# A post-norm decoder layer with routed experts: residuals and weighted expert rows summed by TensorE, logits from composed weights, PSUM divided anew

**Profile.** One profiled execution on the slowest core, in us unless ns is written; L12 is line 12 of the kernel. 1 busy time (PEld: TensorE's weight loads), 2 busy tenths in 40 slices (PEclk: granted clock), 3 DMA queues, 4 the chain that ended last, 5 costly groups with the idle time before them and its releaser, 6 DMA issues.

```text
span 284.1 us, 4297 instructions
## 1 busy us (share of the span) xinstructions
PE 178.3 (63%) x1286; PEld 99.1 (35%) x1288; DVE 184.8 (65%) x427; ACT 172.3 (61%) x629; POOL 143.9 (51%) x160
## 2 busy tenths in 40 slices
PE   3644237296777587778787877776121899999000
PEld 3332115142232242323233324223121788888000
DVE  5799779589989499898788686774351122222053
ACT  2754124878899499899969978995020153342053
POOL 1798785959379566651362233300605024546453
PEclk9995555759999889999799987989855799999855
DMA  4433347930168645234101100000101511000142
GB/s 120 125 103 49 90 114 213 262 84 1 31 135 231 188 121 150 75 59 96 53 19 30 47 13 25 3 0 2 37 0 40 149 45 32 25 29 32 47 126 74
DMA packets 44158, 21.87 MB, mean 77 GB/s; under 512 B 19402, under 2 KB 41040, under 8 KB 44136
## 3 DMA queue, kind: packets, MB, share of 16 engines
q1 hardware_dynamic: 42552, 19.30, 26.3%
q0 software_dynamic: 1152, 2.11, 2.2%
q10 hardware_dynamic: 432, 0.20, 0.3%
HBM read 9.78 MB, written 5.79 MB: 55 GB/s over the span
## 4 chain that ended last, share of the span: by engine, by line
PE 19%; issue 10%; ACT 7%; POOL 6%; DVE 5%; DMA 4%; SPq 0%; POOLq 0%; ACTq 0%; DVEq 0%
ACT cE L1048 6%; PE cS L942 3%; PE oC L833 3%; PE gB L942 3%; POOL xs_d L683 3%; PE oC L958 3%; PE gB L958 2%; PE cS L819 2%; DMA cE<-xs_d 1%; PE cS L933 1%; POOL cV L669 1%; DMA cE<-yg_d 1%; DMA xs_d<-x,slot 1%; DMA yg_d<-ys,row_of 1%; DVE xT_sb L1330 1%
## 5 line engine op out<-in xcount | busy, mean ns | idle before, releaser
L1048 ACT ACTIVATE cE<-cS,cmx 128x256 f32<-128x256 f32 x256 | 119.3, 541 | 17.8 <-DVE cmx L1258 14.7
L1258 DVE TENSOR_REDUCE cmx<-cS 128x2 f32<-128x512 f32 x128 | 82.6, 682 | 18.2 <-PE cS L819 17.5
L819 PE MATMUL cS<-cQ,cK 128*128 128x256 bf16 x256 | 52.4, 302 | 32.4 <-ACT cE L1048 26.4
L1048 ACT ACTIVATION_READ_ACCUMULATOR cE<-cS,cmx 128x1 f32 x256 | 70.1, 274 | 0.0
L833 PE MATMUL oC<-cE,cV 128*32 128x256 f32 x512 | 43.3, 431 | 3.5 <-POOL cV L669 2.9
L819 PEld LDWEIGHTS cS<-cQ,cK 128*128 128x128 bf16 x256 | 17.9, 103 | 73.4 <-ACT cE L1048 64.6
L496 POOL TENSOR_TENSOR prod<-sP,qkv 128x1024 f32<-128x1024 f32 x14 | 34.6, 2482 | 8.0 <-ACT sP L1034 7.3
L744 POOL DMA_INDIRECT yg_d<-ys,row_of x20 | 19.4, 972 | 29.7 <-DVE ys L1315 27.0
L488 POOL TENSOR_TENSOR prod<-qkv 128x1024 f32<-128x1024 f32 x12 | 28.6, 2404 | 8.2 <-ACT qkv L1028 8.2
L683 POOL DMA_INDIRECT xs_d<-x,slot x16 | 16.1, 1007 | 25.0 <-DVE slot L1175 21.3
L669 POOL TENSOR_TENSOR cV<-vOne,crec 128x72 f32<-128x72 f32 x32 | 9.5, 322 | 33.3 <-DVE crec L1183 33.3
(11 more groups left out here) (135 smaller groups left out, 314.4 us busy)
## 6 DMA issues: line engine op xcount, KB each, us to landing
cK<-parts SPq DMA_DIRECT2D x64, 64.0 KB
fc<-c_fc SPq DMA_DIRECT2D x8, 256.0 KB, 4.3
pj<-c_proj SPq DMA_DIRECT2D x8, 256.0 KB, 3.7
cQ<-parts SPq DMA_DIRECT2D x29, 64.0 KB, 2.1
xs_d<-zrow SPq DMA_DIRECT2D x4, 322.5 KB, 4.6
cE<-xs_d SPq DMA_DIRECT2D x8, 129.0 KB
cT_sb<-ctxT SPq DMA_DIRECT2D x4, 256.0 KB, 4.0
yg_d<-zrow SPq DMA_DIRECT2D x4, 256.0 KB, 3.1
```

The lines of the kernel that those rows point to most:

```text
L819: last = mm(cS[n % BANKS][:, hf * S:(hf + 1) * S], cK[:, b % 2, j % 2, x, lt * P:(lt + 1) * P], cQ[:, b % 2, x, :], start=True, stop=True)
L1048: ins = A(cE[:, g % 2, h, :], cS[n % BANKS][:, hf * S:(hf + 1) * S], ACT.Exp, bias=cmx[:, g % 2, hf, j:j + 1], accum_out=csum[:, g % 2, h: ...
L1258: V.tensor_reduce(out=cmx[:, g % 2, :, j], in_=cS[n % BANKS][:, :].rearrange("p (a t) -> p a t", a=2), axis=AX.X, op=ALU.max, negate=True) ...
```

**Timings so far.**

| | before |
|---|---|
| time, median of 3 | 284.34 us (282.15 to 284.6) |
| profiled execution: its own time / its span | 285.87 us / 284.1 us |
| busy PE / DVE / ACT / POOL | 178.3 / 184.8 / 172.3 / 143.9 us |
| first and last start of an exponential of the scores | 46.7 us, 194.0 us |
| mean granted TensorE clock | 0.84 of full speed |

**Computes.**

```python
x = _layernorm(x + _L0_attn_ref(x, Wq, Wk, Wv, Wo, bo))           # self-attention over the 16 heads' view
x = _layernorm(x + _L0_xattn_ref(x, ctx, ctx, Wq, Wk, Wv, Wo))    # softmax over the QUERIES, then divided by its row sum
x = _layernorm(x + _L0_ffn_ref(x, w_g, c_fc, c_proj))             # routed experts
...
logits = xt @ w_g;  top_v, top_i = jax.lax.top_k(logits, TOP_K)   # probs: softmax over the two
exp_rank = cumsum(one_hot(top_i)) - 1                             # first choices first; kept if rank < cap
h = gelu(einsum('ecd,edf->ecf', exp_batches, c_fc));  exp_out = einsum('ecf,efd->ecd', h, c_proj)
out = cb_weight.reshape(T, N_EXP * cap) @ exp_out.reshape(N_EXP * cap, d)
```

**Modification.** Both residuals become terms of a sum in PSUM: the input is added by a product of its transpose with the identity, the bias by a product with a row of ones, and the norm reads the bank itself. The logits stand in eight more columns of the cross-attention projection: the router's weights are centred, composed with the output projection once (W1, W2), and the division by the standard deviation is put on the difference of the two best logits. General banks go from three to two, score banks from four to five. VectorE applies every norm (N6, C6). The tail's steps are entries of the tables. After the experts, TensorE sums residual and weighted rows, with the weights as diagonal matrices that ScalarE builds before the experts; rows lie in HBM so that transfers carry more contiguous bytes. The order of the steps in all tables differs too (left out below, but for the ends).

```diff
-    GENERAL = 3
-    BANKS = 4
+    GENERAL = 2
+    BANKS = 5
-    TAIL = ("C1", "C2", "C4", "C5", "C9", "C10", "R", "R2")
-    WARM = 10
+    WARM = 5
+    HOLD = 22
-    COPIES_BY_ACT = ("C1", "C10", "C4", "C9", "N4", "N9")
+    COPIES_BY_ACT = ("C1", "C4", "N4", "N9", "W1", "W2")
...
     DVE_STEPS = {
...
+        ("C6", 2, 0), ("C2", 3, 0), ("R", 3, 0), ("C5", 3, 0), ("R2", 3, 0), ("C6", 3, 0)],
...
+            if kind == "N5":
+                return [(ln_done[0], QT * (b + 1))]
+            if kind == "C5":
+                return [(ln_done[1], QT * (b + 1)), (log_done, b + 1)]
...
+        def gather(eng, g):
...
+            n = TOPK * GT
+            eng.dma_start(yg[:, g * n:(g + 1) * n, :].rearrange("p r d -> p (r d)"),
+                          yg_d.rearrange("(p g r) d -> g p (r d)", p=P, g=GROUPS)[g]).then_inc(gath[g], 16)
...
             for e in range(0, E, 2):
...
+                rows_ = xs_d[e * CAP:(e + 2) * CAP, :].rearrange("(s r) d -> s r d", s=2)
+                sp.dma_start(xs[:, e // 2, 0:4, :].rearrange("p (s c) d -> p s (c d)", s=2),
+                             rows_[:, 0:MAIN, :].rearrange("s (p c) d -> p s (c d)", c=2)).then_inc(xs_in[e // 2], 16)
+                sp.dma_start(xs[:, e // 2, 4, :], rows_[:, MAIN:CAP, :]).then_inc(xs_in[e // 2], 16)
...
             def scatter(b):
                 pool.wait_ge(slot_done, b + 1)
+                pool.wait_ge(ln_done[1], QT * (b + 1))
...
+                    elif k in ("N5", "C5"):
+                        power("NC".index(k[0]), b)
...
+                if kind == "W1":
+                    nc.tensor.transpose(g[:, 0:P], cwo[:, 0:D], ident)
+                    last = mm(g[:, P:P + E], centre[:, :], wg[:, :], start=True, stop=True)
+                elif kind == "W2":
+                    last = mm(g[:, 0:E], cwo_rows[:, :], resid[:, D:D + E], start=True, stop=True)
...
+                elif kind == "N5":
+                    for q in range(QT):
+                        mm(g[:, q * D:(q + 1) * D], xT_sb[:, b, q * P:(q + 1) * P], ident, start=(q == 0), stop=False,
+                           skip_group_check=True)
+                        mm(g[:, q * D:(q + 1) * D], row1[:, :], bo[0:1, :], start=False, stop=False,
+                           skip_group_check=True)
+                    pe.wait_ge(at_done[0], b + 1)
+                    for q in range(QT):
+                        last = mm(g[:, q * D:(q + 1) * D], aT[:, a, q * P:(q + 1) * P], woT[:, :], start=False,
+                                  stop=True, skip_group_check=True)
+                elif kind == "C5":
+                    W = D + E
+                    for q in range(QT):
+                        mm(g[:, q * W:(q + 1) * W], x1T[:, b, q * P:(q + 1) * P], resid[:, :], start=(q == 0), stop=False,
+                           skip_group_check=True)
+                    pe.wait_ge(at_done[1], b + 1)
+                    for q in range(QT):
+                        last = mm(g[:, q * W:(q + 1) * W], aT[:, a, q * P:(q + 1) * P], cwo[:, :], start=False,
+                                  stop=True, skip_group_check=True)
...
+            def residual(t):
+                mm(sum_of(t), ident, x2[:, t, 0:D], start=True, stop=False, skip_group_check=True)
+            def weighted(g):
+                pe.wait_ge(gath[g], 16)
+                for t in range(g * GT, (g + 1) * GT):
+                    for k in range(TOPK):
+                        last = mm(sum_of(t), dg[:, k, t, :], yg[:, (g * TOPK + k) * GT + t % GT, :], start=False,
+                                  stop=(k == TOPK - 1), skip_group_check=True)
+                last.then_inc(f_sum, 1)
...
+            for e in range(E - 2):
+                rows_transposed(e + 2)
+                up(e + 1)
                 down(e)
+            down(E - 2)
+            up(E - 1)
...
+            for t in range(2):
+                residual(t)
+            down(E - 1)
+            for _ in range(HOLD):
+                mm(cS[2][:, 0:D], ident, ident, start=True, stop=True)
...
+            for t in range(2, TT):
+                residual(t)
+            for g in range(GROUPS):
+                weighted(g)
...
+            for k in range(TOPK):
+                for t in range(TT):
+                    ins = A(dg[:, k, t, :], ident, ACT.Identity, scale=w[:, k, t:t + 1])
...
             def choose(b):
-                dve.wait_ge(log_done, b + 1)
+                await_use(dve, "C5", b)
+                W = D + E
+                logits = [bank("C5", b)[:, q * W + D:(q + 1) * W] for q in range(QT)]
                 for t in tiles:
-                    ins = V.max(top[:, t, :], logits[:, t, :])
+                    ins = V.max(top[:, t, :], logits[t % QT])
...
             def layer_norm(a, b):
-                dve.wait_ge(pre_done[a], b + 1)
+                await_use(dve, "NC"[a] + "5", b)
                 for q in range(QT):
-                    V.bn_stats(stats[:, a, q, :], pre[:, a, q, :]).then_inc(st_done[a], 1)
+                    V.bn_stats(stats[:, a, q, :], sum_in(a, b, q)).then_inc(st_done[a], 1)
...
+            link(V.tensor_tensor(out=dz[:, :], in0=top[:, :, 1], in1=top[:, :, 0], op=ALU.subtract))
+            V.tensor_tensor(out=dz[:, :], in0=dz[:, :], in1=rstd[:, 1].rearrange("p b q -> p (b q)"), op=ALU.mult
+                            ).then_inc(dz_done, 1)
...
             for g in range(GROUPS):
-                for t in tiles:
-                    ins = V.scalar_tensor_tensor(out=res[:, t, :], in0=yg[:, TT + t, :], scalar=w[:, 1, t:t + 1],
-                                                 in1=res[:, t, :], op0=ALU.mult, op1=ALU.add)
-                flink(ins)
                 for t in tiles:
-                    ins = V.bn_stats(fstats[:, t, :], res[:, t, :])
+                    ins = V.bn_stats(fstats[:, t, :], sum_of(t))
```

More of the change, by code:

```diff
@@ L74, in decoder_layer @@
     NONE = 4 * T
+    GT_ROWS = TOPK * TT
     RW = D + 1
@@ L80, in decoder_layer @@
     CV = HD + 1
-    TAIL = ("C1", "C2", "C4", "C5", "C9", "C10", "R", "R2")
-    WARM = 10
-    LAG = 2
+    WARM = 5
+    HOLD = 22
     GROUPS = 4
     GT = TT // GROUPS
-    COPIES_BY_ACT = ("C1", "C10", "C4", "C9", "N4", "N9")
-    APPLY_BY_DVE = {(0, 0), (1, B - 1)}
+    COPIES_BY_ACT = ("C1", "C4", "N4", "N9", "W1", "W2")
     PRODUCT_ON_DVE = {("qk", 0, 0), ("qk", 0, 1), ("pv", 0, 2), ("qk", 1, 0), ("qk", 1, 1), ("pv", 1, 2)}
     PE_STEPS = {
[24 rows of a table removed]
[23 rows of a table added]
     }
     DVE_STEPS = {
[15 rows of a table removed]
[17 rows of a table added]
     }
     ACT_STEPS = {
[11 rows of a table removed]
[11 rows of a table added]
     }
     POOL_STEPS = {
[11 rows of a table removed]
[10 rows of a table added]
     }
     SP_STEPS = {
[9 rows of a table removed]
[9 rows of a table added]
     }
-    last_norm = [(k, B - 1, 0) for k in TAIL]
     def steps_of(table):
-        return [x for unit in sorted(table) for x in table[unit]] + last_norm
+        return [x for unit in sorted(table) for x in table[unit]]
     for table in (PE_STEPS, DVE_STEPS, ACT_STEPS, POOL_STEPS, SP_STEPS):
@@ L192, in decoder_layer @@
             assert mine == sorted(mine), kind
-    use_list = [x for x in steps_of(PE_STEPS) if x[0] in ("A", "ck", "cv", "R") or (x[0][0] in "NC" and x[0] != "C1")]
+    use_list = [x for x in steps_of(PE_STEPS) if x[0] in ("A", "ck", "cv", "R", "W1", "W2") or (x[0][0] in "NC" and x[0] != "C1")]
     use_no = {x: n for n, x in enumerate(use_list)}
@@ L239, in decoder_layer @@
         aT = sb("aT", [P, 2, S])
-        pre = sb("pre", [P, 2, QT, D])
         stats = sb("stats", [P, 2, QT, 6])
-        mv = sb("mv", [P, 2, QT, 2])
-        vare = sb("vare", [P, 2, QT])
+        mv = sb("mv", [P, 2, B, QT, 2])
+        vare = sb("vare", [P, 2, B, QT])
         half = sb("half", [P, 2])
-        rstd = sb("rstd", [P, 2, QT])
+        rstd = sb("rstd", [P, 2, B, QT])
         x1 = sb("x1", [P, B, QT, D])
-        x1T = sb("x1T", [P, S])
+        x1T = sb("x1T", [P, B, S])
         x2 = sb("x2", [P, TT, RW])
-        x2T = sb("x2T", [P, S])
-        ident = sb("ident", [P, P])
+        resid = sb("resid", [P, D + E])
+        ident = resid[:, 0:P]
+        centre = sb("centre", [P, P])
+        cwo_rows = sb("cwo_rows", [P, D])
+        row1 = sb("row1", [1, P])
         minus = sb("minus", [P, P], BF16)
-        logits = sb("logits", [P, TT, E])
         top = sb("top", [P, TT, 8])
@@ L306, in decoder_layer, with sum_of @@
         h_banks, y_banks = [cS[2], cS[3], gB[0], gB[1]], [(cS + gB)[-1 if GENERAL > 2 else 4], oC]
+        def sum_of(t):
+            return (cS + gB + [oC])[t][:, 0:D]
         a_scr = nc.dram_tensor("a_scr", (B, HEADS, S, HD), F32, kind="Internal").ap()
@@ L319, in decoder_layer @@
         c_in = [sem(f"c_in{b}") for b in range(B)]
-        res_in = [sem(f"res_in{b}") for b in range(B)]
+        bo_in = sem("bo_in")
         cw_in = sem("cw_in")
@@ L325, in decoder_layer @@
         cchain = sem("cchain")
```

(251 more changed lines are left out.)

96 lines of the change are left out of this document (27 added, 69 removed), and 139 rows, old and new, of tables (ACT_STEPS, DVE_STEPS, PE_STEPS, POOL_STEPS).

**Outcome.** The edit saved 7.4% of the run time.

The changed kernel takes 263.06 us (median of 4, 261.44 to 263.48) against 283.97 us before in the same comparison: a ratio of 0.926, 95% interval 0.9216 to 0.9304. That is 21 us less, one microsecond beyond the range that was given.

What follows compares the result with a forecast made beforehand. ScalarE was taken to bound the kernel between 46.7 and 194 us. Score stage, last batch, final sums and experts gave 284.3 - 4 - 4 - 3.5 - 1 = 272 us, range 264 to 281.

Steps and rivals of the forecast that it cites:

- the waits in the stage of the scores: Score stage: with copies leaving ScalarE and a fifth score bank cutting its waits before exponentials, about 4 us saved together.
- the fifth score bank: Score stage: TensorE runs one unit further ahead, taking some 2.5 of 12.2 us of waiting; 1 us given back.
- the copies that leave ScalarE: Score stage: copies of the transposed second norm and of the logits leave ScalarE, 1.5 and 1.0 us, all on the path.
- The strongest way to slower: Score stage: TensorE stands behind two held general banks, exponentials starve; 2 us more at each of eight norms, ending at 288 us.
- The last batch after the scores: After the scores: choice runs beside earlier scatters; 11.9 us falls to 6 to 7 us behind them, 4 us counted saved.
- The final sums: Kernel's end: TensorE's diagonal products replace weighing and adding; 9.9 us falls to about 6.5 us, 3.5 us saved.
- The experts: Experts: wider loads and the earlier scatters of the last experts were put at 1 us saved.

**Why the prediction was too cautious.**

**What made the kernel faster.** The main cause is the stage of the scores, from the first to the last start of an exponential, which went from 147.3 to 131.1 us: 16.2 of the 22.7 us between the two profiled spans. ScalarE bounds this stage; its idle time in it fell from 16.3 to 2.6 us, and its busy time by 2.7 us. What took the idle time away is the new order of the steps, together with five score banks in place of four (and two general banks in place of three). With the old order alone put back (three steps moved to fit two general banks) the stage took 151.2 us, and the whole kernel 286.07 us against 284.34 us before, within its interval no difference. With the old division of the banks alone put back the stage took 143.8 us, and with both put back 152.0 us. So the order is worth 8.2 us with four score banks and 20.1 us with five, and the new division 0.8 us in the old order and 12.7 us in the new one. No run has the operations of before in the new order, so what the work moved between engines adds there is not shown; in the old order, as they were placed there, the changed operations made the stage longer, 152.0 us against 147.3 us. The rest of the 22.7 us is 4.4 us behind the scores, 3.8 us in the final sums and 0.6 us ahead of the scores, less 1.4 us in the experts and 0.9 us in the gather.

**The step that failed: the waits in the stage of the scores.** The prediction let the fifth score bank take some 2.5 us of the 12.2 us that ScalarE waited in front of the exponentials, gave 1 us back for the two general banks, and had no term for the order of the steps; with the copies that leave ScalarE this made 4 us, and 16.2 us were measured. With one score bank alone taken away from the changed kernel the stage took 143.5 us, 12.4 us more; with the old order alone put back it took 20.1 us more. Three things were wrong in that step.

- The waits were taken for waits for the next scores. The 12.2 us left out 4.0 us in front of copies, and 6.6 us of ScalarE's waits before end when TensorE has done older attention products, which free the tile that the next exponentials write; TensorE, in order, came to these late. In the old order with five score banks such waits were 8.1 us, the longest 5.24 us; in the changed kernel there are none.
- A lead of one unit more, 0.9 us of exponentials, was taken as worth 2.5 us. But with four banks ScalarE runs dry at eleven places after its start, with 13.3 us in all, and at three places with 2.3 us in all with five. At the longest, 3.34 us, TensorE had some 5 us of other products in one go before the next scores, where four filled banks hold 3.6 us of exponentials. At the next, 3.25 us, a norm's products came late and at a lower clock, and VectorE stood 3.60 us for them with the next maximum behind: a pair of products took 0.79 us instead of 0.48 us where the granted clock was 0.50, the lower of its two levels of 1.2 and 2.4 GHz. TensorE had waited 1.97 us just before, and in the changed kernel the clock was 1.00 in this stretch. The Trainium skill ("TensorE: Matmul & The Clock Gate", section "HAM oscillation — how this bites in real kernels") describes a kernel in which TensorE's waits between bursts lower its clock, so that the next burst starts cold; the 0.50 behind the wait agrees with it.
- The order of the steps was not in the sum at all, though the change rewrites all five tables. It was worth 20.1 us with five score banks.

**The strongest way to slower** was TensorE standing in order behind the two general banks while the exponentials starve. In the new order the general banks were not the place: with three general banks and four score banks the stage was 143.8 us, with two and four 143.5 us. In the old order two general banks made TensorE wait 2.8 us for a bank still being read, 0.3 us with three. But an engine that stands in order in front of what the exponentials need is what the old order shows: with it and the old division of the banks the new operations took 287.71 us, 1.1% more than the kernel before.

**The last batch after the scores** was right: 4 us were predicted, and from the last exponential to the landing of the last scatter it went from 25.0 to 20.6 us, 4.4 us. From the start of the power in the last norm to the start of the last scatter it went from 11.9 to 6.2 us (189.22 to 195.45), where the power, the application and the scatters were to take 6 to 7 us. One detail differs: the choice of experts starts at 186.47 us, just when the last of the earlier scatters has been issued, so it runs beside the norm and not beside those scatters.

**The final sums** were right: 3.5 us were predicted for weighing and adding by TensorE, and from the landed rows to the start of the last application it went from 10.0 to 6.2 us, 3.8 us. The gather in front of them took 0.9 us more (3.75 us from the last scatter's landing, 2.83 before), which was not in the sum.

**The experts** were wrong in sign: 1 us of gain was predicted, for wider loads and earlier scatters, and from the first product to the last scattered row they took 44.2 us instead of 42.8 us. The loads did gain a little: from the first issue to the landing of the first pair's rows it took 4.92 us before and 4.47 us after, 4.47 to 4.80 us in all traces with the wider loads. But the shorter warm-up, five dummy products instead of ten, left the granted clock at 0.50 and the first expert's first four products at 2.50 us; with ten the clock was 1.00, these products took 1.34 us, and the experts 42.8 us as before. So with the warm-up put back the earlier scatters show no gain of their own.

**What to carry to other kernels.**

Where one engine fills banks in order for another, ask at each place how long the longest run of other work between two fills is, waits included, and compare it with the work that the filled banks hold (here some 5 us against 3.6 us). Ask too what else the second engine waits for: a deeper rotation of what it reads does not free the tile that it writes. Here the same division of the banks was worth 0.8 us in one order and 12.7 us in another, so the depth of a rotation and the order of the steps are to be judged as a pair, and a change that rewrites a schedule needs a term for it in the sum. Idle time of the engine that bounds a stage is to be read over the whole stage and in front of all its instructions, not from the row of its main one.

**What the runs showed that was not expected.**

A good part of the waits in front of the exponentials, 6.6 us before and 8.1 us with five score banks in the old order, were for the tile that the exponentials write and not for scores, though the profile names VectorE's maximum or nothing as what ended most of them.

With the same operations and order, four score banks instead of five did more than let ScalarE run dry. A pair of fp32 products in a stretch at a granted clock of 0.50 took 0.79 us instead of 0.48 us, which lengthened the very run of products that caused the next wait. Over a whole execution, four of each, the clock was 0.852 to 0.894 with four score banks and 0.882 to 0.941 with five; these ranges overlap, so a lower clock over the whole execution is likely and not shown.

Half as many, twice as wide pieces made the load of a pair of experts' rows from HBM only 0.1 to 0.45 us shorter (4.92 us before, 4.47 to 4.80 us after). The Trainium skill ("DMA: Bandwidth & Descriptors", section "Anatomy of one DMA — SWDGE (gpsimd) path") puts the fixed part of a transfer that GpSimd issues at about 2 us. The landing of the last scatter, 2.30 us for 128 rows, agrees with it; no run here splits the time of the load.
